# Recurrent stage with narrow projection products, a five-element cell scan and a five-step loop; one-hots of the weighted stage made one by one

**Profiler page.** One profiled execution on the slowest core, in us unless ns is written; L12 is line 12 of the kernel. 1 busy time (PEld: TensorE's weight loads), 2 busy tenths in 40 slices (PEclk: granted clock), 3 DMA queues, 4 the chain that ended last, 5 costly groups with the idle time before them and its releaser, 6 DMA issues. The chain is left out here.

```text
span 23006.6 us, 1176346 instructions
## 1 busy us (share of the span) xinstructions
PE 18717.2 (81%) x481596; PEld 14213.4 (62%) x481597; DVE 11550.6 (50%) x41818; ACT 8372.6 (36%) x40217; POOL 7772.3 (34%) x12846
## 2 busy tenths in 40 slices
PE   0000555678887777899999999999999999999998
PEld 0000333343334666588888888888888888888886
DVE  6401333357776555555555555555555555555555
ACT  1000000138884111144444444444444444444443
POOL 6776777327777777200000000000000000000000
PEclk9999777789999888899999999999999999999999
DMA  1001333200002333300000000000000000000000
GB/s 39 1 8 43 105 105 105 55 13 2 2 2 53 99 99 99 81 2 2 2 2 2 2 2 2 2 2 2 2 2 2 2 2 2 2 2 2 2 2 13
DMA packets 371800, 554.41 MB, mean 24 GB/s; under 512 B 178954, under 2 KB 256174, under 8 KB 370350
## 3 DMA queue, kind: packets, MB, share of 16 engines
q0 software_dynamic: 263728, 455.21, 7.8%
q1 hardware_dynamic: 108030, 98.71, 1.3%
HBM read 493.23 MB, written 60.22 MB: 24 GB/s over the span
## 5 line engine op out<-in xcount | busy, mean ns | idle before, releaser
L1361 PE MATMUL banks<-ls_xp,ls_sel 128*128 128x64 f32 x37500 | 5507.9, 283 | 47.8 <-DVE ls_w L1428 10.2
L1348 POOL TENSOR_TENSOR ls_d<-ls_tf,ls_cell 128x2 f32<-128x2 f32 x6250 | 1233.3, 197 | 12009.0 <-ACT ls_tf L1392 12009.0
L1361 PEld LDWEIGHTS banks<-ls_xp,ls_sel 128*128 128x128 f32 x37500 | 4653.7, 191 | 818.2 <-issue 162.1
L1376 PE MATMUL banks<-ls_w,ls_ht 128*2 128x64 f32 x200000 | 3930.9, 219 | 0.0
L518 PE MATMUL banks<-ag_rows,ag_pick 128*128 128x256 f32 x3328 | 1203.1, 525 | 3055.5 <-DMA ag_rows<-y_table,ag_idx 3021.9
L1434 DVE STREAM_TRANSPOSE ls_f_cols<-banks 128x64 f32<-128x64 f32 x6250 | 1564.6, 250 | 3323.6 <-PE banks L1370 3323.6
L1392 ACT ACTIVATE ls_tf<-ls_f_cols 128x2 f32<-128x2 f32 x6250 | 1280.2, 205 | 5257.6 <-DVE ls_f_cols L1434 5257.6
L1376 PEld LDWEIGHTS banks<-ls_w,ls_ht 128*2 128x2 f32 x200000 | 3093.3, 85 | 0.0
L518 PEld LDWEIGHTS banks<-ag_rows,ag_pick 128*128 128x128 f32 x3328 | 829.8, 261 | 3428.3 <-DMA ag_rows<-y_table,ag_idx 2425.0
L1381 PE MATMUL banks<-ls_w,ls_ht 128*2 128x64 f32 x100000 | 2535.1, 219 | 0.2 <-issue 0.2
L1370 PE MATMUL banks<-ls_w,ls_ht 128*1 128x64 f32 x100000 | 2520.2, 218 | 0.0
(11 more groups left out here) (307 smaller groups left out, 20586.3 us busy)
## 6 DMA issues: line engine op xcount, KB each, us to landing
ag_rows<-y_table,ag_idx POOLq DMA_INDIRECT x1664
mx_rows<-alpha_dst_table,mx_idx POOLq DMA_INDIRECT x1664
at_rows<-wh_table,at_idx POOLq DMA_INDIRECT x1664
projections<-xp_out SPq DMA_DIRECT2D x49, 512.0 KB, 2.6
rec_table<-st_rec,st_idx POOLq DMA_INDIRECT x1563, 2.1
ls_xp<-projections SPq DMA_DIRECT2D x1250, 20.0 KB
rec_table<-zero POOLq DMA_DIRECT2D x5, 2496.0 KB, 18.3
rec_part<-rec_table SPq DMA_DIRECT2D x5, 2496.0 KB, 20.1
```

The source lines that it names most:

```text
L1361: x = nc.tensor.matmul(bank[:, 0:HD], sel[:, u, :], xp[:, b, lo:lo + HD], start=True, stop=False)
L1376: m = nc.tensor.matmul(banks_ig[s][32 * j:32 * j + 2, 0:HD], ht[:, v, c, 1 - r:3 - r], w[:, c, j, lo:lo + HD], start=False, stop=(r, c) == ...
```

**Old kernel.**

| | us |
|---|---|
| median of 3 runs | 23011.62 (23006.66 to 23015.54) |
| the profiled execution's own time | 23008.32 |
| its span | 23006.6 |
| recurrent stage, first to last product h | 9629.0 to 22861.3 |
| attention, first to last gather | 7162.7 to 9378.9 |
| PE busy | 18717.2 (81%) |
| DVE busy | 11550.6 (50%) |
| ACT busy | 8372.6 (36%) |
| POOL busy | 7772.3 (34%) |

**Task.**

```python
e = leaky_relu(alpha_src[idx_i] + alpha_dst[idx_j], 0.2)
ex = exp(e - m[idx_i]);  att = ex / denom[idx_i]
out = segment_sum(att[:, :, None] * Wh[idx_j], idx_i)
```

```python
x_proj = einsum('btd,gd->btg', x, W_ih) + b_ih + b_hh
def step(carry, xp):
    h, c = carry
    i, f, g, o = split(xp + h @ W_hh.T, 4)
    c = sigmoid(f) * c + sigmoid(i) * tanh(g)
    h = sigmoid(o) * tanh(c)
```

**Modification.** In the recurrence the projections of a node are no longer put into the banks by three products with 128 columns of weights but by twelve with one or two columns at the four positions (L1369, L1374, L1380 of the changed kernel). The banks are single, so each group of four waits until DVE has turned the bank of the step before (`turned`, which starts at 3). The unread products are a function `awake()` and stand behind each of the three groups, twelve to a step; in the first step of a round only behind the first. The scan has five elements. f goes through `ACT.Sigmoid`, so the constants are not needed and ACT's copy of the cell is gone; the scaling of weights and biases follows that. A loop round holds five steps; SP loads the projections of three and of two steps in turn, 2500 loads. In the attention four `tensor_scalar` of 128 columns take the place of one `tensor_tensor` of 512.

```diff
+                for u in range(q * GU, (q + 1) * GU):
+                    m = vec.tensor_scalar(pick[:, u, :], g["iota"][:, :], g["LO"][:, ds(i * U + u, 1)], None, ALU.is_equal)
+                m.then_inc(picked, 1)
-                one_hots(nc, g, pick, i, q * GU, GU).then_inc(picked, 1)
...
-    SC = 5
-    d = sb("ls_d", [P, 2, 2 * SC + 1])
+    SC = 3
+    d0, d1 = sb("ls_d0", [P, 2 * SC]), sb("ls_d1", [P, 2 * SC])
...
+            with sp.Fori(1, ROUNDS) as i:
+                for b in range(2):
+                    sp.wait_ge(xp_used, i * 2 + (b - 1))
+                    load(b, g["xp"][ds(i * PER + b * TILES[0], TILES[b]), :])
...
-                    nc.gpsimd.tensor_tensor(d1[:, 2:2 * SC:SC], tf[:, :], c_now, ALU.mult).then_inc(scan_in, 1)
+                    nc.gpsimd.tensor_tensor(d1[:, 1:SC + 2:SC], sf[:, :], c_now, ALU.mult).then_inc(scan_in, 1)
...
-                    for bank, lo in ((banks_f[s], HD), (banks_ig[s], 0), (banks_o[s], HD)):
-                        x = nc.tensor.matmul(bank[:, 0:HD], sel[:, u, :], xp[:, b, lo:lo + HD], start=True, stop=False)
-                    for j in range(4):
-                        nc.tensor.matmul(g["ps"][6][32 * j:32 * j + 1, :], wake[:, 0:1], wake[:, :], start=True, stop=True, tile_position=(0, 32 * j))
+                    pe.wait_ge(turned, i * (3 * PER) + (3 * k + 1))
+                    for j in range(4):
+                        nc.tensor.matmul(bank_f[32 * j:32 * j + 1, 0:HD], sel[:, u, j, 0:1], xp[:, b, HD:2 * HD],
+                                         start=True, stop=False, tile_position=(0, 32 * j))
+                    awake()
+                    pe.wait_ge(turned, i * (3 * PER) + (3 * k + 2))
+                    for j in range(4):
+                        nc.tensor.matmul(bank_ig[32 * j:32 * j + 2, 0:HD], sel[:, u, j, :], xp[:, b, 0:HD],
+                                         start=True, stop=False, tile_position=(0, 32 * j))
+                    if k > 0:
+                        awake()
+                    pe.wait_ge(turned, i * (3 * PER) + (3 * k + 3))
+                    for j in range(4):
+                        x = nc.tensor.matmul(bank_o[32 * j:32 * j + 1, 0:HD], sel[:, u, j, 1:2], xp[:, b, HD:2 * HD],
+                                             start=True, stop=False, tile_position=(0, 32 * j))
+                    if k > 0:
+                        awake()
                     pe.wait_ge(h_ready, i * PER + (k + 1))
...
-                    nc.scalar.activation(tf[:, :], tf_cols[:, 0:33:32], ACT.Tanh).then_inc(f_act, 1)
+                    nc.scalar.activation(sf[:, :], f_cols[:, 0:33:32], ACT.Sigmoid).then_inc(f_act, 1)
...
-                    nc.scalar.activation(tc[:, :], c_now, ACT.Tanh).then_inc(tc_ready, 1)
-                    nc.scalar.copy(d1[:, 3:2 * SC:SC], c_now)
+                    nc.scalar.activation(tc[:, :], c_now, ACT.Tanh, scale=0.5).then_inc(tc_ready, 1)
...
-                    vec.tensor_tensor_scan(cell[:, :], d0, d1, 0.0, ALU.mult, ALU.add).then_inc(scanned, 1)
+                    vec.tensor_tensor_scan(cell[:, 0:2 * SC - 1], d0[:, 0:2 * SC - 1], d1[:, 0:2 * SC - 1], 1.0, ALU.mult, ALU.add).then_inc(scanned, 1)
```

More of the change, by code:

```diff
@@ L1244, in _ @@
             for row in (w[:, 0, :], w[:, 1, :], b_ih[:, :]):
-                for a, b in ((0, 2 * HD), (3 * HD, 4 * HD)):
+                for a, b in ((0, HD), (3 * HD, 4 * HD)):
                     v = row.rearrange("p (j k) -> p j k", j=4)[:, :, a:b]
@@ L1306, in stage_lstm @@
     R = 8
+    PER = LU
+    TILES = (3, 2)
     w = sb("ls_w", [P, 2, 4, D])
     xp = sb("ls_xp", [P, 2, 2 * HD])
-    sel = sb("ls_sel", [P, LU, P])
-    tf_cols, ti_cols, to_cols = sb("ls_f_cols", [P, HD]), sb("ls_ig_cols", [P, HD]), sb("ls_o_cols", [P, HD])
-    tf, to, tc = sb("ls_tf", [P, 2]), sb("ls_to", [P, 2]), sb("ls_tc", [P, 2])
-    SC = 5
-    d = sb("ls_d", [P, 2, 2 * SC + 1])
+    sel = sb("ls_sel", [P, max(TILES), 4, 2])
+    f_cols, ig_cols, o_cols = (sb(f"ls_{k}_cols", [P, HD]) for k in ("f", "ig", "o"))
+    sf, to, tc = sb("ls_sf", [P, 2]), sb("ls_to", [P, 2]), sb("ls_tc", [P, 2])
+    SC = 3
+    d0, d1 = sb("ls_d0", [P, 2 * SC]), sb("ls_d1", [P, 2 * SC])
     cell = sb("ls_cell", [P, 2 * SC])
-    ht = sb("ls_ht", [P, 2 * LU, 2, 3])
+    PAD = 1
+    ht = sb("ls_ht", [P, LU, 2, 3])
     free = sb("ls_free", [P, 1])
     wake = sb("ls_wake", [P, 512], BF16)
-    d1, d0 = d[:, 0, 1:2 * SC + 1], d[:, 1, 0:2 * SC]
-    c_now = cell[:, SC - 1:2 * SC:SC]
-    banks_f, banks_ig, banks_o = [[g["ps"][3 * s + k] for s in range(2)] for k in range(3)]
+    c_now = cell[:, 1:SC + 2:SC]
+    bank_f, bank_ig, bank_o, bank_wake = g["ps"][0], g["ps"][1], g["ps"][2], g["ps"][6]
     w_loaded, zeroed, gates_ready, turned, f_act, scan_in, scanned, tc_ready, h_ready, kept, xp_used = (sem("ls_" + n) for n in (
@@ L1331, in load @@
             def load(b, rows):
-                sp.dma_start(xp[0:LU * R, b, :], rows.rearrange("u (r n) -> (u r) n", r=R)).then_inc(xp_in[b], 16)
+                sp.dma_start(xp[0:TILES[b] * R, b, :], rows.rearrange("u (r n) -> (u r) n", r=R)).then_inc(xp_in[b], 16)
             for b in range(2):
-                load(b, g["xp"][b * LU:(b + 1) * LU, :])
-            with sp.Fori(0, N // (2 * LU) - 1) as i:
+                load(b, g["xp"][b * TILES[0]:b * TILES[0] + TILES[b], :])
+            with sp.Fori(1, ROUNDS) as i:
@@ L1337, in _ @@
                 for b in range(2):
-                    sp.wait_ge(xp_used, i * 2 + (b + 1))
-                    load(b, g["xp"][ds((i * 2 + (b + 2)) * LU, LU), :])
+                    sp.wait_ge(xp_used, i * 2 + (b - 1))
+                    load(b, g["xp"][ds(i * PER + b * TILES[0], TILES[b]), :])
         @block.gpsimd
         def _(pool):
-            pool.memset(free[:, :], 0.0).then_inc(kept, 2)
+            pool.memset(free[:, :], 0.0).then_inc(kept, 1)
             pool.wait_ge(zeroed, 5)
-            with pool.Fori(0, N // PER) as i:
+            with pool.Fori(0, ROUNDS) as i:
@@ L1346, in _, with awake @@
                 for k in range(PER):
                     pool.wait_ge(f_act, i * PER + (k + 1))
[L1348 removed]
+                    nc.gpsimd.tensor_tensor(d1[:, 1:SC + 2:SC], sf[:, :], c_now, ALU.mult).then_inc(scan_in, 1)
         @block.tensor
         def _(pe):
+            def awake():
+                for j in range(4):
+                    nc.tensor.matmul(bank_wake[32 * j:32 * j + 1, :], wake[:, 0:1], wake[:, :], start=True, stop=True, tile_position=(0, 32 * j))
```

73 lines of the change are left out of this document (34 added, 39 removed).

**Predicted.** The recurrence was taken as bound by a 2.12 us ring through PE, DVE and ACT, the attention by POOL. 66 + 27 + 64 = 157 us won gave 22,855 us, range 22,795 to 23,000.

**After the run.** Run time went down by 0.66%.

The changed kernel takes 22861.23 us (median, 22855.64 to 22864.36), the kernel before 23013.58 on the same chip (23006.66 to 23015.87): a ratio of 0.9934 with a 95% interval of 0.9917 to 0.9951. That is 152 us less, where 157 were forecast (22,855). The profiled span is 22853.9 us for 23006.6.

What follows compares the result with a forecast made beforehand.

Steps and rivals of the forecast that it cites:

- The scan: Recurrence step: five scan elements instead of ten, at 2.1 ns an element, save 10.5 ns a step, 66 us.
- The round's end: Recurrence: a first step with one unread group instead of three ends the 43 ns stall on 625 rounds, 27 us won.
- the budget behind it: First step of a round: PE's work counted from the h product, 0.14 for the branch, free at 1.80, h due at 2.33.
- PE's fill: Other recurrence steps: projections and unread products fit the gap before h, ending at 2.10, with 0.22 us left.
- All that was costed at nothing: Recurrence: narrow products, extra unread ones, new waits, sigmoid, ACT's copy, one-column o products and SP's doubled loads add no time.
- The one-hots: Attention: 208 half-turns each lose a 0.33 us gather hold, 69 us, less 5 allowed for the new instructions: 64 us won.
- The row for it: First sum's mean gather of 948 ns beside L526, taken as evidence that the new one-hot form hardly holds POOL's gathers.
- (a): Scan has a floor and half the attention one-hots' gain goes into message products: 59 us won, 22,953; chance 0.14.
- (b): Nothing arrives: round's end costs 43 ns 1250 times (-27), attention one-hots give 32 us; about 23,007; chance 0.05.
- (c): Attention: new one-hots hold POOL throughout, gathers wait 1.07 instead of 0.68 us, 81 us lost; 23,000 to some 23,080; chance 0.05.
- (d): Recurrence: PE becomes late because f32-to-bf16 changes cost 0.11 us three times a step; 550 us, 23,470; chance 0.10.
- (e): Recurrence: PE's clock falls without wide products, f, i and g products double, 4.2 ms, 27,200; chance 0.04.

Runs made afterwards that it cites:

- the full first step: Changed kernel with all three unread groups, instead of one, in the first step of a round too: 22982.58 us, ratio 0.9988 to the kernel before.
- the five groups: Changed kernel with five unread groups instead of three in four of a round's five steps: 23885.80 us (one run).
- the scan of ten: Changed kernel with the cell scan stretched again to ten elements, everything else as it is: 22913.22 us, ratio 0.9957 to the kernel before.
- the maxima: Changed kernel, that stage's one-hots made one by one: 22870.87 us; its diagonals too: 22784.59 us, again 22778.05 us.
- the short form with two inputs: Fastest kernel (22778.05 us) with attention one-hots as four two-input tensor_tensor of 128 columns, first sum's also altered: 22835.58 us (one run).
- long one-hots: Fastest kernel (22778.05 us) with first sum's one-hots as one one-input tensor_scalar of 512 columns, attention's also altered: 22835.58 us (one run).

**Why the prediction was right, point by point.**

**The scan.** Forecast 10.5 ns a step, 66 us. The two kernels' steps differ by 9.3 inside a round (2113.2 to 2104.0), 58 us. One profile is too few for the last nanoseconds: eight profiles of kernels with the short scan and no late PE run from 2100.2 to 2104.3 with a mean of 2102.1, four with the long one from 2111.5 to 2113.2 with a mean of 2112.0. That is 9.8 ns, 62 us. The size came out, but not quite by the slope of a long scan: the scan itself is only 7 to 8 ns shorter (178 or 179 to 171), some 1.5 ns an element instead of 2.1. From its start to the start of the cell's tanh, averaged over the steps of four profiles with the long scan and five with the short, 212.8 ns became 204.0, so ACT follows about 1 ns sooner; and about 1 more lies between the start of ACT's tanh of i and g and the scan (242.2 to 241.0).

**The round's end.** Forecast 27, measured 26.5 (the tenth position's 42 ns on 625 rounds), and 27 in the kernel before with nothing but the first step's unread products removed. The gain was right, the budget behind it wrong: PE is free at 1.99 after the product for h (the o projection at 15882.19 and 0.11 for it), not 1.80, because 0.14 for the branch should have been 0.34. That it cost nothing is luck: with h due at 2.32 the error had 0.52 to fall into; the full first step shows what it does when it has less.

**PE's fill.** Each start was met within 0.01 us, and the slack of 0.22 is confirmed by the five groups. All that was costed at nothing was nothing, as the scan of ten shows; and only four of the 6250 steps take over 2.2 us, 3 us more in all, so SP's loads did not hold PE beyond that.

**The one-hots.** Forecast 64 us, measured 68.8 less busy time on POOL in the changed kernel and 63 by themselves. The message products' hold did not move in size (48 us). The row for it was the right one, but the reason given was in part wrong. The mean of 948 beside L526 does not say that a gather passes such an instruction, only that it loses little by it: in the first sum of the kernel before, 126 of the 131 gathers that start 0.125 us or more after an L526, with at least 0.14 of it left, end 0.80 to 0.83 after it, but it is so short that they take 0.98 us on average. The new one-hots hold gathers in the same way, 4 us in all.

The Trainium skill, "SBUF — State Buffer", section "Who interferes with whom", was weighed there: its half on two inputs in SBUF is what the kernel before, the maxima and the short form with two inputs all show. Its half on the two-port mode, by which whichever comes second is fully blocked, was set aside too soon: in the first sum with long one-hots 33 of 34 gathers that start late wait for the end of the one-input instruction. Where the gather was first the instruction takes 0.59 us instead of 0.54, so it waits too, but not for the whole gather. Which mode the form ran in no row shows directly; but from 128 to 512 columns the median of the first sum's form grows from 0.342 to 0.543 us, 0.52 ns a column, and that of the form with two inputs from 0.285 to 0.686, 1.04 ns a column.

**The rivals.** (a) was wrong for this change: the scan's link gave 8.8 of the 10.5 ns, and the message products took none of the one-hots' gain. But the mechanism of its second half is real: in the maxima the hold moved to the next instruction and cost more than it had. (b) went with it. (c): the new one-hots do hold a gather, but only until the one of the four that runs is over, never for 1.07 us; the longest of those 374 gathers takes 1.05 us, where (c) comes to 1.28 and 0.39 more. (d): between f32 and bf16 groups there is no gap; the f projection's four products take 0.11 (15002.19 to 15002.30), the unread group 0.22 (15002.30 to 15002.52), and the 0.11 between the o products and the wide projections is gone with the wide projections (15001.97 + 0.22 = 15002.19). The Trainium skill, "TensorEngine Tiling (Array Packing)", section "Key Properties", has the engine drain when the tiling mode changes; the trace agrees in so far as the gap stood only where the width changed. That this, and not another property of the wide products, caused it wasn't tested. (e): the clock stayed at 1.00, even with no unread products at all.

The sum: 58 + 26.5 + 68 = 152.5 us, for a difference of 152.7 in the spans; the 68 is the attention from its first gather to its last, 2216.2 us before and 2148.5 after.

**What to carry to other kernels.**

In a chain that walks around several engines, only the links count, and a budget for the engine that fills its gap, start by start from the timeline, tells how much filling is free: here it was right to 0.01 us in the ordinary step, and wrong only where the branch's price had been read beside another gap that hid part of it. Where GpSimd's gathers set the pace, look at which vector instructions run when a gather starts. Make them short, since a held gather waits for the end of the one that runs; give them one SBUF input where that is possible, since a gather may then start later under one and still get through; and take all of them in the stage at once, since a gather freed from one may only meet the next. A low mean beside an instruction does not show that it lets gathers through: look at those that start in the middle of it. The maxima show both the loss from half of it and the gain from the whole, 62 us.

**What the runs showed of the hardware.**

- A gather that starts under a vector instruction with two SBUF inputs ends 0.81 to 0.82 us after that instruction does, and so did 33 of 34 that started 0.15 us or more after a one-input compare of 512 columns. Gathers that started in its first 0.14 us mostly passed, and the compare took 0.59 us instead of 0.54 where they started 0.12 to 0.14 us after it.
- On average a gather lost 0.31 us under the long two-input one-hots, 0.08 under four short two-input ones, 0.044 under the long one-input ones and 0.01 under the short one-input ones of the attention; these means also depend on where under the instruction the gathers of a stage start.
- A loop's end on PE, with two waits behind the branch, costs 0.34 us from the last product of a round to the first of the next (0.38 in one profile); with one wait, in the kernel before, 0.25. Narrow products without a branch follow at once.
- PE's clock stayed at the 2.4 GHz level in 13 ms of recurrence with the narrow products alone, without the unread ones.
- The same ring of PE, DVE and ACT took 2100.2 to 2104.3 ns from profile to profile, 26 us over 6250 steps. No cause for it was found.
